# Second layer's experts: shared expert in pieces, one stage without loops, gates turned half a batch at a time

## The chip, the cores and the metric

The kernel runs on one core of a Trainium2 chip. TensorE (PE) multiplies, with weight loads beside it (PEld); VectorE (DVE), ScalarE (ACT) and GpSimd (POOL) work on rows; SyncE (SP) issues the transfers. The engines run side by side and are tied together by semaphores alone. The metric is the device time of one execution in microseconds (us).

## The reference

Four layers of attention or a scan, each followed by a feed-forward part, on 4 x 1024 rows of 128 float32 numbers. The change touches the second layer's feed-forward part:

```python
h = _layernorm(x, axis=-1) * (1 + cb) + sb              # per batch
xf = h.reshape(-1, 128)                                 # S = 4096 rows
scores = softmax(xf @ gate_weight.T, axis=-1).T         # 8 experts x 4096
vals, idx = top_k(scores.reshape(-1), 2 * S)            # the best 8192 of all
gate = zeros((8, S)).at[idx // S, idx % S].add(vals)
h1 = gelu(einsum('sd,edf->esf', xf, W1) + b1)           # f = 512
y = einsum('esf,efd->esd', h1, W2) + b2
out = einsum('es,esd->sd', gate, y)
shared = gelu(xf @ Ws1 + bs1) @ Ws2 + bs2               # a ninth expert for all rows
x = x + gb * (out + shared)
```

The best 8192 scores are found by a threshold that is built bit by bit in 30 steps: each step counts how many scores reach the candidate.

## The kernel before

`moe_global` (L1752) does this in two blocks, "gates" and then "experts", with a barrier between. Rows lie in 32 tiles of 128, eight to a batch; a chunk is half a batch, 512 rows (`NCH` = 2 in a batch).

**Gates.** A loop over four batches (L1774, L1810, L1879). DVE takes the statistics of a batch (`ln_vector_normalise`: statistics L102, aggregation L108, scaling L114), POOL the power between them (L121, L123), PE transposes eight tiles into `ps_t` (L130), DVE modulates them into `hid` (L139) and copies that to `g_hT` (L1816), PE makes the logits (L1780), DVE keeps them in `sc` (L1818). After the loop: softmax with the Exp on ACT (L1823 to L1829, L1875), and the search (L1839 to L1850). In a step DVE compares and counts (L1840), PE sums the counts over partitions with a matmul by ones (L1785), DVE makes `inc` (L1845), the next candidate `cand` (L1847) and the threshold so far, `thr` (L1850), one after the other. Then ties are ranked (L1852 to L1864, totals by PE in L1788 to L1790), the gates are written (L1866), and all 32 tiles of gates are turned by PE (L1796) and copied to `gateT` (L1870).

**Experts.** A second loop over the batches (L1893, L1901, L1909), each turn 18 units: two chunks by nine experts, the shared one first (`units`, e = 0). A unit is "hidden", four float32 matmuls of 512 columns (L1148), Gelu on ACT (L1181), and "product", 16 matmuls of 128 columns into one of two buffers `ps_y` (L1158). Every float32 matmul shows as two records. PE's order in a loop turn is: hidden of the next unit, then product of this one. The biases b2 enter as a matmul of nine rows, one behind each quarter of the shared unit's product (L1891). DVE adds each product to `acc`, weighted by the gate (L1202), and after nine units does the residual (L1215, L1220). A loop turn begins with a DVE copy of the batch's turned gates to `gT` (L1902), for which PE waits (L1894).

After the stage the block "recycle" clears semaphores, and the weights of the last two layers are loaded.

Of the kernel before, what the change touches and what calls it, by code (L numbers as in the profile page):

```python
# [17 lines left out]
ds = bass.ds  # L18
# [1733 lines left out]
def moe_global(nc, t):  # L1752

    F, NF = 512, 4
    NE = EXPERTS + 1

    units = [(c, e) for c in range(NCH) for e in range(NE)]
    E8 = EXPERTS  # L1760
    BITS = 30
    with ExitStack() as ctx:
# [5 lines left out]
                tot=([P, E8 * NTILES], F32), room=([P, 1], F32), ones256=([P, E8 * NTILES], F32))  # L1768
        open_sems(nc, ctx, t, "moe1_", FFN_SEMS + " lg_ps lg_done v mm gate_tr gate_ready s_exp m1")
        with nc.Block("gates") as block:  # L1770
            @block.tensor
            def _(pe):
                await_loads(pe, t, "gwT")
                with pe.Fori(0, B) as b:  # L1774
                    ln_tensor_transpose(nc, pe, t, b)
                    pe.wait_ge(t.hT_ready, b * NCH + NCH)
                    for c in range(NCH):
                        for j in range(4):
                            k = c * 4 + j
                            mm = nc.tensor.matmul(t.ps_o[0][:, k * E8:(k + 1) * E8], t.hid[:, 0, c, j * P:(j + 1) * P],  # L1780
                                                  t.gwT[:, :], start=True, stop=True)
                    mm.then_inc(t.lg_ps, 1)
                for i in range(BITS):
                    pe.wait_ge(t.v, 7 + 3 * i)
                    nc.tensor.matmul(t.ps_o[1][:, 0:2], t.ones[:, :], t.cnt[:, :], start=True, stop=True).then_inc(t.mm, 1)  # L1785
                V = 7 + 3 * BITS
                pe.wait_ge(t.v, V + 1)
                nc.tensor.matmul(t.ps_o[1][:, 0:2], t.ones[:, :], t.cnt[:, :], start=True, stop=True)  # L1788
                nc.tensor.matmul(t.ps_s[0][:, 0:E8 * NTILES], t.tri[:, :], t.flag[:, :], start=True, stop=True)
                nc.tensor.matmul(t.ps_s[1][:, 0:E8 * NTILES], t.ones[:, :], t.flag[:, :], start=True, stop=True)\  # L1790
                    .then_inc(t.mm, 1)
                pe.wait_ge(t.gate_ready, 1)
                for k in range(NTILES):
                    if k % 4 == 0 and k >= 8:
                        pe.wait_ge(t.m1, k // 4 - 1)
                    mm = nc.tensor.transpose(t.ps_t[k // 4 % 2][0:NE, (k % 4) * P:(k % 4 + 1) * P], t.gate[:, k, :],  # L1796
                                             t.ident[:, :])
                    if k % 4 == 3:
                        mm.then_inc(t.gate_tr, 1)

            @block.vector
            def _(dve):
                n = [0]

                def does(ins):

                    n[0] += 1
                    ins.then_inc(t.v, 1)
                    dve.wait_ge(t.v, n[0])
                with dve.Fori(0, B) as b:  # L1810
                    ln_vector_normalise(nc, dve, t, b)

                    ln_vector_modulate(nc, dve, t, b, 1, CB, SB, [t.hid[:, 0, c, :] for c in range(NCH)])
                    for c in range(NCH):
                        dve.wait_ge(t.hT_ready, b * NCH + (c + 1))
                        nc.vector.tensor_copy(t.g_hT[:, ds(b * T + c * CHUNK, CHUNK)], t.hid[:, 0, c, :]).then_inc(t.h_done, 1)  # L1816
                    dve.wait_ge(t.lg_ps, b + 1)
                    nc.vector.tensor_copy(t.sc[:, ds(b * NT, NT), :],  # L1818
                                          t.ps_o[0][:, 0:NT * E8].rearrange("p (j e) -> p j e", e=E8)).then_inc(t.lg_done, 1)
                dve.wait_ge(t.lg_done, B)  # L1820
                dve.wait_ge(t.h_done, B * NCH)

                does(nc.vector.tensor_reduce(t.sc_mx[:, :], t.sc[:, :, :], AX, ALU.max))  # L1823
                does(nc.vector.tensor_tensor(t.sc[:, :, :], t.sc[:, :, :], bc_last(t.sc_mx[:, :], E8), ALU.subtract))
                dve.wait_ge(t.s_exp, 1)
# [5 lines left out]
                does(nc.vector.memset(t.cnt[:, :], 0.0))  # L1831
                flat = t.sc_e[:, :, :].rearrange("p e n -> p (e n)")
                nc.vector.memset(t.ones256[:, :], 1.0).then_inc(t.act_done, 1)
                nc.vector.memset(t.thr[:, :], 0).then_inc(t.act_done, 1)
                nc.vector.memset(t.cand[:, :], 1 << (BITS - 1)).then_inc(t.act_done, 1)
                dve.wait_ge(t.act_done, 3)
                for i in range(BITS):
                    bit = 1 << (BITS - 1 - i)

                    does(nc.vector.tensor_scalar(t.flag[:, :], flat, t.cand[:, :].bitcast(F32), None, ALU.is_ge, ALU.add,  # L1840
                                                 accum_out=t.cnt[:, 0:1]))
                    assert n[0] == 7 + 3 * i
                    dve.wait_ge(t.mm, i + 1)

                    does(nc.vector.tensor_scalar(t.inc[:, :], t.ps_o[1][:, 0:1], float(TOPK_ALL), float(bit),  # L1845
                                                 ALU.is_ge, ALU.mult))
                    nc.vector.scalar_tensor_tensor(out=t.cand[:, :], in0=t.inc[:, :], scalar=bit >> 1, in1=t.thr[:, :],  # L1847
                                                   op0=ALU.bitwise_or, op1=ALU.bitwise_or).then_inc(t.y_done, 1)
                    dve.wait_ge(t.y_done, i + 1)
                    does(nc.vector.tensor_tensor(t.thr[:, :], t.inc[:, :], t.thr[:, :], ALU.bitwise_or))  # L1850
                thr = t.thr[:, :].bitcast(F32)
                does(nc.vector.tensor_scalar(t.rank[:, :], flat, thr, None, ALU.is_gt, ALU.add, accum_out=t.cnt[:, 0:1]))  # L1852
                does(nc.vector.tensor_scalar(t.flag[:, :], flat, thr, None, ALU.is_equal))
                assert n[0] == 8 + 3 * BITS
                dve.wait_ge(t.mm, BITS + 1)

                does(nc.vector.tensor_scalar(t.room[:, :], t.ps_o[1][:, 0:1], -1.0, float(TOPK_ALL), ALU.mult, ALU.add))
                does(nc.vector.tensor_copy(t.tot[:, :], t.ps_s[1][:, 0:E8 * NTILES]))
                does(nc.vector.tensor_tensor_scan(t.ones256[:, :], t.ones256[:, :], t.tot[:, :], 0.0, ALU.mult, ALU.add))
                does(nc.vector.tensor_tensor(t.tot[:, :], t.ones256[:, :], t.tot[:, :], ALU.subtract))  # L1860
                does(nc.vector.tensor_tensor(t.tot[:, :], t.ps_s[0][:, 0:E8 * NTILES], t.tot[:, :], ALU.add))
# [3 lines left out]
                does(nc.vector.memset(t.gate[:, :, 0:1], 1.0))  # L1865
                nc.vector.tensor_tensor(t.gate[:, :, 1:NE], t.rank[:, :].rearrange("p (e n) -> p n e", e=E8),  # L1866
                                        t.sc_e[:, :, :].rearrange("p e n -> p n e"), ALU.mult).then_inc(t.gate_ready, 1)
                for k in range(NTILES // 4):
                    dve.wait_ge(t.gate_tr, k + 1)
                    nc.vector.tensor_copy(t.gateT[:, k * CHUNK:(k + 1) * CHUNK], t.ps_t[k % 2][0:NE, :]).then_inc(t.m1, 1)  # L1870

            @block.scalar
            def _(act):
                act.wait_ge(t.v, 2)
                nc.scalar.activation(t.sc[:, :, :], t.sc[:, :, :], ACT.Exp).then_inc(t.s_exp, 1)  # L1875

            @block.gpsimd
            def _(pool):
                with pool.Fori(0, B) as b:  # L1879
                    ln_pool_rstd(nc, pool, t, b)  # L1880

        open_sems(nc, ctx, t, "moe1b_", "h_done act_done y_done acc_done gated_done x_done gT_here")
        open_sb(nc, ctx, t, gT=([NE, T], F32), e_hT=([P, T], F32), gb=([P, NT, NE], F32))
        with nc.Block("experts") as block:
            @block.tensor
            def _(pe):
                await_loads(pe, t, "f1_w1 f1_w2 b2_rows")

                def biases(c, j, out):

                    return nc.tensor.matmul(out, t.gT[:, c * CHUNK + j * P:c * CHUNK + (j + 1) * P], t.b2_rows[:, :],  # L1891
                                            start=False, stop=True)
                with pe.Fori(0, B) as b:  # L1893
                    pe.wait_ge(t.gT_here, b + 1)  # L1894
                    experts_tensor(nc, pe, t, b, lambda e, f: t.f1_w1[:, e, f * P:(f + 1) * P],
                                   lambda e, f: t.f1_w2[:, e, f, :],
                                   lambda c: t.g_hT[:, ds(b * T + c * CHUNK, CHUNK)], NF, units, biases)

            @block.vector
            def _(dve):  # L1900
                with dve.Fori(0, B) as b:  # L1901
                    nc.vector.tensor_copy(t.gT[:, :], t.gateT[:, ds(b * T, T)]).then_inc(t.gT_here, 1)  # L1902
                    experts_vector(nc, dve, t, b, units, lambda b, c, j, e: None if e == 0 else
                                   t.gate[:, ds(b * NT + (4 * c + j), 1), e:e + 1].rearrange("p a e -> p (a e)"), 1, NE)

            @block.scalar
            def _(act):
                await_loads(act, t, "b1_cols")
# [459 lines left out]
```

## Time and profile before

| | us |
|---|---|
| median of 3 runs | 4553.99 (4552.72 to 4554.21) |
| profiled execution | 4555.21 |
| its span | 4553.1 |
| PE busy in the span | 4068.2 (89%) |
| DVE, ACT busy | 2696.5 (59%), 2634.8 (58%) |

The stage of the change lies between about 1425 and 2100 us of the span. The profile gives, for each engine, the records of its instructions with start and length; the timeline lists them in order and says, in brackets, how long the engine had been idle and what released it.
### The profile page before, as it was taken

The numbers are of one execution on the slowest core, as the hardware profiler recorded it, in microseconds if no ns is written. First come the engines' busy times: TensorE is split into PE (matmuls) and PEld (weight loads), VectorE is DVE, ScalarE is ACT, GpSimd is POOL, SyncE is SP. The second block draws the span as 40 slices with busy tenths as digits, with TensorE's granted clock in tenths as the row PEclk, the third lists the DMA queues.
The fourth block names the chain that finished last, engine by engine and source line by source line (L and its number), as shares of the span: only waits on it lengthen the run. The fifth ranks groups of instructions, "written<-read, shape, count | busy, mean of one in ns | idle before, by whom it ended". The sixth has DMA issues, their size and how long they took to land. (4 is left out here: it accounts for less than half of the span.)

```text
span 4553.1 us, 84110 instructions
## 1 busy us (share of the span) xinstructions
PE 4068.2 (89%) x30810; PEld 2681.1 (59%) x30810; DVE 2696.5 (59%) x9137; ACT 2634.8 (58%) x5867; POOL 284.7 (6%) x328
## 2 busy tenths in 40 slices
PE   6989999987965599997999999999849999999997
PEld 4565655655743467665666665666535565655655
DVE  5656666654444311113776767767677767677676
ACT  1868777782342133333776767767417767677674
POOL 0111111110031000000000000000120000000000
PEclk7999999998987699998999999999969999999998
DMA  2000000001000000000000000000000000000000
GB/s 72 2 2 2 2 2 2 2 2 48 1 1 0 1 1 0 0 0 20 8 6 7 8 6 6 6 6 8 1 2 8 8 6 6 6 8 6 6 8 19
DMA packets 22108, 34.92 MB, mean 8 GB/s; under 512 B 4313, under 2 KB 18530, under 8 KB 21218
## 3 DMA queue, kind: packets, MB, share of 16 engines
q1 hardware_dynamic: 21730, 29.94, 2.1%
q8 instruction: 229, 3.75, 0.3%
q14 instruction: 149, 1.22, 0.1%
HBM read 27.84 MB, written 2.10 MB: 7 GB/s over the span
## 5 line engine op out<-in xcount | busy, mean ns | idle before, releaser
L574 ACT COPY pT_L<-ps_t 128x512 f32<-128x512 f32 (+1 forms) x1280 | 644.2, 547 | 634.8 <-PE ps_t L375 630.1
L566 ACT ACTIVATE sc_L<-sc_L,low_L 128x128 f32<-128x128 f32 (+7 forms) x1024 | 797.2, 780 | 22.9 <-DVE low_L L473 19.4
L375 PE MATMUL ps_t<-ident,sc_L 128*128 128x128 f32 x4608 | 661.7, 280 | 36.7 <-DVE sc_L L483 18.4
L375 PEld LDWEIGHTS ps_t<-ident,sc_L 128*128 128x128 f32 x4608 | 504.1, 141 | 292.5 <-issue 185.3
L364 PE MATMUL ps_s<-kT_L,qT_L 64*128 64x512 f32 (+3 forms) x3072 | 645.1, 522 | 4.2 <-DVE sc_L L467 1.7
L388 PE MATMUL ps_o<-pT_L,vv_L 128*64 128x256 f32 (+1 forms) x5120 | 554.5, 363 | 5.0 <-DVE oT_L L487 5.0
L483 DVE TENSOR_SCALAR sc_L<-sc_L,rinv_L 128x128 f32<-128x128 f32 (+7 forms) x1024 | 486.0, 517 | 18.3
L388 PEld LDWEIGHTS ps_o<-pT_L,vv_L 128*64 128x64 f32 x5120 | 347.8, 137 | 235.4 <-issue 41.8
L1158 PEld LDWEIGHTS ps_o<-f_w,hid_F 128*128 128x128 f32 x3328 | 393.2, 192 | 65.2 <-issue 59.3
L364 PEld LDWEIGHTS ps_s<-kT_L,qT_L 64*128 64x128 f32 x3072 | 249.3, 185 | 290.3 <-issue 171.3
L467 DVE TENSOR_SCALAR_CACHE_REDUCE sc_L<-ps_s 128x512 f32<-128x512 f32 x512 | 332.2, 686 | 129.2 <-PE ps_s L364 129.2
L473 DVE CUSTOM_DVE_ANT_0 sc_L<-ps_s,mask_L 128x128 f32<-128x128 f32 (+3 forms) x512 | 230.4, 488 | 297.5 <-PE ps_s L364 297.5
L1031 ACT ACTIVATE sc_L<-sc_L,low_L 128x896 f32<-128x896 f32 (+7 forms) x512 | 398.9, 790 | 1.9 <-DVE low_L L927 1.9
L1158 PE MATMUL ps_o<-f_w,hid_F 128*128 128x128 f32 x3328 | 398.9, 276 | 0.3 <-ACT hid_F L1181 0.3
L1181 ACT ACTIVATE hid_F<-ps_s,b_cols 128x512 f32<-128x512 f32 x288 | 197.9, 687 | 335.7 <-PE ps_s L1148 335.7
L1202 DVE SCALAR_TENSOR_TENSOR acc_F<-ps_o,gate,acc_F 128x128 f32<-128x128 f32 x256 | 72.7, 344 | 367.2 <-PE ps_o L1158 366.7
L473 DVE CUSTOM_DVE_ANT_0 sc_L<-ps_s,mask_L,low_L 128x128 f32<-128x128 f32 (+3 forms) x512 | 261.1, 547 | 39.5 <-DVE sc_L L467 39.5
L1148 PE MATMUL ps_s<-g_hT,f_w 128*128 x576 | 266.1, 607 | 14.9 <-DVE gT L1902 14.9
L1039 ACT COPY pT_L<-ps_t 128x512 f32<-128x512 f32 x384 | 217.5, 602 | 106.3 <-PE ps_t L818 104.9
L345 PE MATMUL ps_o<-hT_L,wbuf_L 128*128 128x512 f32 x432 | 225.8, 604 | 12.4 <-DVE vv_L L493 12.4
L818 PE MATMUL ps_t<-ident,sc_L 128*128 128x128 f32 x1536 | 222.7, 280 | 10.8 <-ACT qT_L L1048 4.8
L808 PE MATMUL ps_s<-kT_L,qT_L 32*128 32x512 f32 (+3 forms) x1536 | 184.0, 549 | 43.4 <-DVE low_L L927 37.6
(330 smaller groups left out, 5164.2 us busy)
## 6 DMA issues: line engine op xcount, KB each, us to landing
wbuf_L<-in_wqkv SPq DMA_DIRECT2D x64, 192.0 KB, 2.3
f_w<-in_f_w SPq DMA_DIRECT2D x2, 2304.0 KB, 11.0
f_w<-in_f_w SPq DMA_DIRECT2D x2, 1024.0 KB, 7.1
out_x<-x SPq DMA_DIRECT2D x4, 512.0 KB, 3.2
wmod<-in_wmod SPq DMA_DIRECT2D x1, 1536.0 KB, 6.6
w_out<-in_w_out SPq DMA_DIRECT2D x2, 512.0 KB, 4.3
cos<-in_cos SPq DMA_DIRECT2D x1, 512.0 KB, 5.3
sin<-in_sin SPq DMA_DIRECT2D x1, 512.0 KB, 6.3
```

Of the source, the lines that this page charges most:

```text
L345: mm = nc.tensor.matmul(ps, t.wbuf[:, w:w + C], t.hT[:, c * CHUNK:(c + 1) * CHUNK], start=True, stop=True)
L364: mm = nc.tensor.matmul(SCORES[c % 2][h][:, 0:k1 - k0], t.qT[half(h), side, i * P:(i + 1) * P], t.kT[half(h), kv_side(n), k0:k1], start=Tr ...
L375: mm = nc.tensor.transpose(TURNED[c % 2][:, (q * H + h) * P:(q * H + h + 1) * P], t.sc[:, i % SLOTS, h, (k + q) * P:(k + q + 1) * P], t.id ...
L388: mm = nc.tensor.matmul(VALUES[half(h), q0:2 * P], t.vv[:, kv_side(n), k, half(h)], t.pT[:, j % 2, k * H + h, q0:2 * P], start=(k == 0), s ...
L467: nc.vector.tensor_scalar(out, src, 0.0, 3e38, ALU.add, ALU.min, accum_out=t.low0[:, r:r + 1])\
L473: nc.vector.tensor_tensor_reduce(out, src, t.mask[:, CHUNK - (k1 - k0):CHUNK], 1.0, before, ALU.add, ALU.min, t.low[:, r:r + 1]).then_inc( ...
L483: nc.vector.tensor_scalar(row, row, t.rinv[:, at0 + h:at0 + h + 1], None, ALU.mult).then_inc(t.norm_done, 1)
L566: nc.scalar.activation(t.sc[:, i % SLOTS, h, 0:w], t.sc[:, i % SLOTS, h, 0:w], ACT.Exp, bias=t.low[:, r:r + 1], scale=-1.0, accum_out=t.rs ...
L574: nc.scalar.copy(t.pT[:, i // 2 % 2, k * H:(k + m) * H, (i % 2) * P:(i % 2 + 1) * P], TURNED[c % 2][:, 0:m * H * P].rearrange("p (j c) -> ...
L1031: nc.scalar.activation(row(i, h, 0, w), row(i, h, 0, w), ACT.Exp, bias=t.low[:, r:r + 1], scale=-1.0, accum_out=t.rsum[:, r:r + 1])\
L1148: nc.tensor.matmul(t.ps_h[i % 4], w1(e, f), hT(c), start=True, stop=True).then_inc(t.h_done, 1)
L1158: mm = nc.tensor.matmul(t.ps_y[u % 2][:, j * C:(j + 1) * C], t.hid[:, u % 2, f, j * P:(j + 1) * P], w2(e, f), start=(f == 0), stop=(f == n ...
```

## The change

- One block instead of two, and no loops: all batches are written out, so every wait has a constant.
- Batch b+1's statistics and aggregation stand on DVE ahead of batch b's modulation; modulation writes `g_hT` directly, and the copy L1816 goes.
- The shared expert leaves the unit list, which has 64 units now. Its work, eight chunks of hidden and product, is cut into 64 pieces (one hidden matmul, or one quarter product) on PE: five behind the logits of each of the first three batches (two ahead of the next transposes, three behind), nine behind the fourth, 34 behind the 30 count matmuls, six behind the totals. Gelu goes to `hid`, and ACT copies each finished chunk from PSUM to a new buffer `base`.
- ACT's Exp stands in its order between the shared Gelus of chunk 2 and the copy of chunk 1.
- In the search `thr` of step i is computed behind the count of step i + 1, under semaphores of its own; the constants are filled while ACT does the Exp.
- Gates are turned four tiles at a time, for chunk 0 ahead of the first product, for each other chunk behind the product of expert 6 of the chunk before. Biases are four matmuls in a row for a chunk, into `ps_t`; DVE begins a chunk with one addition of biases and `base` into `acc`.
- The semaphores of the stage are 31 instead of 28.

```diff
-    units = [(c, e) for c in range(NCH) for e in range(NE)]
+    NC = B * NCH
+    units = [(c, e) for c in range(NC) for e in range(1, NE)]
+    PIECES = 2 * NC * NF
+    NORM_PIECES, SOFTMAX_PIECES, TAIL_PIECES = 19, 5, 6
...
+        LOGITS, SHARED_Y, COUNT, TOTALS = t.ps_o[0], t.ps_o[1], t.ps_t[0], t.ps_t[1]
...
+                def shared_hidden(c, f):
+                    i = c * NF + f
+                    if f == 0:
+                        pe.wait_ge(t.hT_ready, c + 1)
+                    if i >= 4:
+                        pe.wait_ge(t.sh_act, i - 3)
+                    nc.tensor.matmul(t.ps_h[f], t.f1_w1[:, 0, f * P:(f + 1) * P], t.g_hT[:, c * CHUNK:(c + 1) * CHUNK],
+                                     start=True, stop=True).then_inc(t.sh_h, 1)
+
+                def shared_product(c, j):
+                    if j == 0:
+                        pe.wait_ge(t.sh_act, (c + 1) * NF)
+                        if c:
+                            pe.wait_ge(t.sh_out, c)
+                    for f in range(NF):
+                        mm = nc.tensor.matmul(SHARED_Y[:, j * C:(j + 1) * C], t.hid[:, c % 2, f, j * P:(j + 1) * P],
+                                              t.f1_w2[:, 0, f, :], start=(f == 0), stop=(f == NF - 1))
...
+                def biases(c):
+                    pe.wait_ge(t.gateT_done, c + 1)
+                    for j in range(4):
+                        k = c * CHUNK + j * P
+                        mm = nc.tensor.matmul(t.ps_t[c % 2][:, j * C:(j + 1) * C], t.gateT[:, k:k + P], t.b2_rows[:, :],
+                                              start=True, stop=True)
...
+                for b in range(B):
+                    logits(b)
+                    if b + 1 < B:
+                        pieces(k, k + 2)
+                        ln_tensor_transpose(nc, pe, t, b + 1)
+                        pieces(k + 2, k + 5)
+                        k += 5
+                pieces(k, NORM_PIECES + SOFTMAX_PIECES)
...
                 for i in range(BITS):
...
+                    pe.wait_ge(t.counted, i + 1)
+                    nc.tensor.matmul(COUNT[:, 0:2], t.ones[:, :], t.cnt[:, :], start=True, stop=True).then_inc(t.mm, 1)
+                    pieces(k + inside * i // BITS, k + inside * (i + 1) // BITS)
...
+                pieces(PIECES - TAIL_PIECES, PIECES)
+                hidden(0)
+                for u in range(NU):
+                    c, e = units[u]
+                    if u + 1 < NU:
+                        hidden(u + 1)
+                    if u == 0:
+                        turn_gates(0)
+                    product(u)
+                    if u == 0:
+                        biases(0)
+                    if e == E8 - 2 and c + 1 < NC:
+                        turn_gates(c + 1)
+                    if e == E8 and c + 1 < NC:
+                        biases(c + 1)
...
+                ln_vector_normalise(nc, dve, t, 0)
+                for b in range(B):
+                    if b + 1 < B:
+                        ln_vector_stats(nc, t, b + 1)
+                        ln_vector_aggregate(nc, dve, t, b + 1)
+                    modulate(b)
+                    if b + 1 < B:
+                        ln_vector_scale(nc, dve, t, b + 1)
+                    scores(b)
...
+                    if i:
+                        raise_threshold(i - 1)
                     dve.wait_ge(t.mm, i + 1)
...
+                def begin(c):
+                    dve.wait_ge(t.bias_ps, c + 1)
+                    dve.wait_ge(t.sh_out, c + 1)
+                    nc.vector.tensor_tensor(t.acc[:, :, :], t.ps_t[c % 2].rearrange("p (j c) -> p j c", c=C),
+                                            t.base[:, 4 * c:4 * c + 4, :], ALU.add).then_inc(t.begun, 1)
...
+                shared_gelu(0)
+                for c in range(NC):
+                    if c + 1 < NC:
+                        shared_gelu(c + 1)
+                    if c == 1:
+                        act.wait_ge(t.v, 2)
+                        nc.scalar.activation(t.sc[:, :, :], t.sc[:, :, :], ACT.Exp).then_inc(t.s_exp, 1)
+                    shared_out(c)
```

## Rows read from the trace of the kernel before

**Rows 1.** The page, its head: span of the profiled execution.

```profile
span 4553.1 us, 84110 instructions
```

**Rows 2.** Windows: length; PE, PEld, DVE, ACT, POOL busy us (instructions); clock, DMA.

```profile
1425.40:1478.20 52.80, 22.88 (x96) 19.67 (x96) 27.75 (x117) 0.00 (x0) 7.62 (x8) 0.53 0.00 0
...
1481.60:1536.40 54.80, 17.61 (x60) 15.03 (x60) 28.91 (x152) 0.00 (x0) 0.00 (x0) 0.50 0.00 0
1552.50:2097.00 544.50, 531.42 (x2944) 381.11 (x2944) 90.36 (x301) 202.12 (x292) 0.00 (x0) 0.99 0.00 0
```

**Rows 3.** Timeline, second norm cycle: start, us, engine, line, operation [idle before].

```profile
1439.12 1.64 DVE L102 BATCH_NORM_STATS2 ln_st_F<-x 128x6 f32 x8 [0.36 <-issue]
1440.91 0.64 DVE L108 BATCH_NORM_AGGREGATE ln_mv_F<-ln_st_F 128x2 f32<-128x6 f32 x8 [0.15 <-DVE ln_st_F L102]
...
1443.77 2.14 DVE L114 TENSOR_SCALAR xn_F<-x,ln_mv_F,ln_rs_F 128x128 f32 x8 [2.22 <-POOL ln_rs_F L123]
...
1444.94 2.14 PE L130 MATMUL ps_t<-ident,xn_F 128*128 128x128 f32 x8 [6.55 <-DVE xn_F L114]
...
1446.27 1.66 DVE L139 TENSOR_SCALAR hid_F<-ps_t,modT 128x512 f32<-128x512 f32 x2 [0.36 <-PE ps_t L130]
...
1447.99 3.58 PE L1780 MATMUL ps_o<-gwT,hid_F 128*128 128x8 f32 x16 [0.91 <-DVE hid_F L139]
```

**Rows 4.** Timeline, one step of the threshold search.

```profile
1500.44 0.59 PE L1785 MATMUL ps_o<-cnt,ones 128*128 128x2 f32 x2 [1.24 <-DVE flag L1840]
1501.14 0.16 DVE L1845 TENSOR_SCALAR inc<-ps_o 128x1 int32<-128x1 f32 x1 [0.75 <-PE ps_o L1785]
...
1501.52 0.16 DVE L1850 TENSOR_TENSOR thr<-inc,thr 128x1 int32<-128x1 int32 x1
1501.72 0.48 DVE L1840 TENSOR_SCALAR_CACHE_REDUCE flag<-sc_e,cand 128x256 f32<-128x256 f32 x1
...
1502.26 0.59 PE L1785 MATMUL ps_o<-cnt,ones 128*128 128x2 f32 x2 [1.23 <-DVE flag L1840]
```

**Rows 5.** Timeline, from the totals to the turned gates.

```profile
1539.92 0.16 DVE L1857 TENSOR_SCALAR room<-ps_o 128x1 f32<-128x1 f32 x1 [2.67 <-PE ps_s L1790]
...
1544.04 5.05 PE L1796 MATMUL ps_t<-ident,gate 128*9 128x128 f32 x24 [4.23 <-DVE gate L1866]
...
1549.25 1.22 PE L1796 MATMUL ps_t<-ident,gate 128*9 128x128 f32 x8 [0.16 <-DVE gateT L1870]
```

**Rows 6.** Timeline, experts: a quarter product, a bias pair, one whole unit.

```profile
1560.89 1.16 PE L1158 MATMUL ps_o<-f_w,hid_F 128*128 128x128 f32 x8
...
1561.97 0.48 PE L1891 MATMUL ps_o<-b_rows,gT 9*128 9x128 f32 x2
...
1562.39 1.16 PE L1158 MATMUL ps_o<-f_w,hid_F 128*128 128x128 f32 x8
...
1572.50 3.60 PE L1148 MATMUL ps_s<-g_hT,f_w 128*128 x8
...
1575.94 3.73 PE L1158 MATMUL ps_o<-f_w,hid_F 128*128 128x128 f32 x32
...
1579.51 3.60 PE L1148 MATMUL ps_s<-g_hT,f_w 128*128 x8
```

**Rows 7.** Timeline, first hidden matmuls of the second batch.

```profile
1688.10 8.82 PE L1148 MATMUL ps_s<-g_hT,f_w 128*128 x16 [4.33 <-DVE gT L1902]
```

**Rows 8.** Windows elsewhere: before and after a fall, and under gate transposes.

```profile
981.00:984.40 3.40, 1.59 (x20) 1.00 (x18) 2.80 (x14) 3.38 (x8) 0.46 (x1) 1.00 0.00 0
985.00:988.20 3.20, 3.20 (x43) 1.97 (x36) 2.20 (x7) 0.50 (x2) 0.00 (x0) 0.50 0.01 3
1547.00:1550.50 3.50, 3.29 (x20) 1.37 (x18) 3.15 (x5) 0.00 (x0) 0.00 (x0) 0.83 0.00 0
```

**Rows 9.** Timeline, ACT's table load as the experts begin.

```profile
1551.63 1.28 ACT L1181 ACT_TABLE_LOAD   x1 [72.09 <-PEq L1770]
```

**Rows 10.** Windows, 40 us of the first layer's experts, written out.

```profile
1250.00:1290.00 40.00, 40.00 (x233) 29.37 (x233) 13.88 (x47) 13.30 (x23) 0.00 (x0) 1.00 0.00 1
```

More of the change, by code:

```diff
@@ L1771, in _, with logits @@
+        LOGITS, SHARED_Y, COUNT, TOTALS = t.ps_o[0], t.ps_o[1], t.ps_t[0], t.ps_t[1]
+        with nc.Block("experts") as block:
             @block.tensor
             def _(pe):
-                await_loads(pe, t, "gwT")
-                with pe.Fori(0, B) as b:
-                    ln_tensor_transpose(nc, pe, t, b)
+                def logits(b):
                     pe.wait_ge(t.hT_ready, b * NCH + NCH)
[L1777 to L1781, printed above, removed]
-                    mm.then_inc(t.lg_ps, 1)
@@ L1790, in _ @@
-                nc.tensor.matmul(t.ps_s[1][:, 0:E8 * NTILES], t.ones[:, :], t.flag[:, :], start=True, stop=True)\
-                    .then_inc(t.mm, 1)
[L1792 to L1799, printed above, removed]
+                    if b:
+                        pe.wait_ge(t.lg_done, b)
@@ new lines, in pieces, with hidden @@
+                def pieces(k0, k1):
+                    for k in range(k0, k1):
+                        m = k // NF
+                        if m == 0:
+                            shared_hidden(0, k % NF)
+                        elif m % 2 and m < 2 * NC - 1:
+                            shared_hidden((m + 1) // 2, k % NF)
+                        else:
+                            shared_product(m // 2 - 1 if m < 2 * NC - 1 else NC - 1, k % NF)
+                def hidden(u):
+                    c, e = units[u]
+                    for f in range(NF):
+                        i = u * NF + f
+                        if i >= 4:
+                            pe.wait_ge(t.act_done, i - 3)
+                        else:
+                            pe.wait_ge(t.sh_act, (NC - 1) * NF + f + 1)
+                        nc.tensor.matmul(t.ps_h[f], t.f1_w1[:, e, f * P:(f + 1) * P], t.g_hT[:, c * CHUNK:(c + 1) * CHUNK],
+                                         start=True, stop=True).then_inc(t.h_done, 1)
@@ new lines, in product @@
+                def product(u):
+                    c, e = units[u]
+                    pe.wait_ge(t.act_done, (u + 1) * NF)
+                    if u >= 2:
+                        pe.wait_ge(t.acc_done, (u - 1) * 4)
+                    elif u == 1:
+                        pe.wait_ge(t.sh_out, NC)
+                    else:
+                        pe.wait_ge(t.lg_done, B)
+                    for j in range(4):
+                        for f in range(NF):
+                            mm = nc.tensor.matmul(t.ps_y[u % 2][:, j * C:(j + 1) * C], t.hid[:, u % 2, f, j * P:(j + 1) * P],
+                                                  t.f1_w2[:, e, f, :], start=(f == 0), stop=(f == NF - 1))
+                    mm.then_inc(t.y_done, 1)
@@ new lines, in _ @@
+                keep_turned(0)
+                for u, (c, e) in enumerate(units):
+                    if e == 1:
+                        begin(c)
+                    dve.wait_ge(t.y_done, u + 1)
+                    for j in range(4):
+                        k = 4 * c + j
+                        if e > 1:
+                            dve.wait_ge(t.acc_done, (u - 1) * 4 + (j + 1))
+                        nc.vector.scalar_tensor_tensor(out=t.acc[:, j, :], in0=t.ps_y[u % 2][:, j * C:(j + 1) * C],
+                                                       scalar=t.gate[:, k, e:e + 1], in1=t.acc[:, j, :],
+                                                       op0=ALU.mult, op1=ALU.add).then_inc(t.acc_done, 1)
+                    if e == E8 - 1 and c + 1 < NC:
+                        keep_turned(c + 1)
+                    if e == E8:
+                        residual(c)
@@ L1884, in moe_global @@
[L1884 to L1908, printed above, removed]
-                with act.Fori(0, B) as b:
-                    experts_scalar(nc, act, t, b, NF, units, ACT.Gelu_apprx_tanh,
-                                   lambda e, f: t.b1_cols[:, e * NF + f:e * NF + f + 1])
```

132 lines of the change are left out of this document (86 added, 46 removed).

## Prediction, before the changed kernel ran

> **What bounds the kernel now.** I read the page first, for the span [rows 1], then a table of busy times by stretch of the second layer's experts, which the diff rewrites [rows 2], then the order of time inside each stretch. I laid the ends of the stretches at the first norm (1425.4), the last scores (1478.2), the first and the last search step (1481.6, 1536.4), the first hidden matmul (1552.5) and the end of the last product on TensorE (PE, 2097.0). The three long ones have different limits. In the norms (52.8 us) PE is busy 22.88 us at clock 0.53, in the threshold search (54.8 us) 17.61 us at clock 0.50: there a chain passes from engine to engine and PE mostly waits. In the experts (544.5 us) PE is busy 531.42 us at clock 0.99 [rows 2]: PE is the limit, and only less PE work, or the holes in it, is worth anything. So the question for every edit is which of these it touches.
>
> One norm cycle is 13.2 us (52.8 / 4): statistics 1.64 and aggregation 0.64 on VectorE (DVE), a wait of 2.22 for POOL, scaling 2.14, eight transposes 2.14, modulation 1.66, and sixteen logits passes 3.58, all in a row [rows 3]. One search step is 1.82 us, from one count matmul to the next [rows 4]: 0.70 from the count's start on PE to `inc`, 0.38 to `thr` with `cand` halfway, 0.20 to the next count on DVE, 0.54 from there to PE. In the experts a unit (one expert, 512 rows) takes 7.01 us: hidden 3.44, product 3.57 [rows 6], 72 times. Between two batches PE idles 4.33 us behind the residual and the copy `gT`, and then runs slowly: sixteen passes of the hidden kind take 8.82 us where 16 x 0.43 = 6.9 is the usual [rows 6, 7].
>
> **Norms.** The DVE copy of the modulated half (L1816) goes. Batch b+1's statistics and aggregation now stand ahead of batch b's modulation, so POOL's power runs beside it; the price is paid once, at the start: about 1.64 + 0.15 + 0.64 less a wait of 0.4 = 2.1 us more before the first logits [rows 3]. These used to end at 1438.4 (one cycle of 13.2 before 1447.99 + 3.58 = 1451.6), so now 1440.5. After them a cycle holds on PE: logits, two pieces of the shared expert, transposes, three pieces. A piece is a quarter of a hidden or product half unit: 3.44 / 4 = 0.86 us at the full clock (2.4 GHz), 1.72 at half (1.2 GHz) [rows 6]. So a cycle of PE is 3.58 + 2.14 + 5 x 1.72 = 14.3 us at half [rows 3], and half of it, 7.2, at full. DVE needs about 1.64 + 0.64 + 1.66 + 2.14 + 0.6 of gaps = 6.7, so PE stays the later. PE is now busy without a hole from 1437 on. Elsewhere such a stretch brings the clock back: after the batch boundary it came back within the 8.82 us above [rows 7], and under the gate transposes alone it rose inside 1547 to 1550.5 (0.83 on average) [rows 8]. I take 5.5 us at half, 2.8 lost: the fourth logits end at 1440.5 + 3 x 7.2 + 2.8 = 1464.9. Bounds: no loss (1462.1), all at half (1483.4).
>
> **Softmax.** Nine more pieces stand on PE ahead of the first count: 9 x 0.86 = 7.7 us. DVE's own path there is the 3.4 us between the two stretches [rows 2], plus a table load on ScalarE (ACT), 1.28 us [rows 9], since ACT now runs Gelu before the Exp and Gelu again after it, plus up to 0.9 for the Gelu of piece 15 that stands before the Exp in ACT's order: 5.6. The pieces hide it and are themselves the later by 2.1. First count on PE: 1472.6. (Before, 1482.2: first step 1481.6 plus 0.54.)
>
> **Search.** `thr` moves behind the count, into the time in which DVE waits for PE: 0.20 less. Behind each count matmul stands one piece, in four steps of 30 two (34 in all). At the full clock the 0.70 on PE shrinks; it lies between half, 0.35, and 0.70, and I take 0.5, since part of it is the way to DVE, which doesn't follow PE's clock. Step: 0.5 + 0.19 + 0.20 + 0.54 = 1.43 (1.28 to 1.63). PE needs 0.3 + 0.86 = 1.16 in a step, so a piece fits; with two, 0.3 + 1.72 = 2.02. Sum: 26 x 1.43 + 4 x 2.02 = 45.3 us, against 54.8. At half PE would be the limit: 34 x 1.72 + 30 x 0.5 = 73.5 us. The waits for ACT inside pieces cost nothing: a Gelu is 0.69 us (202.12 / 292 [rows 2]), and the next piece that needs one comes a step or more later.
>
> **From search to experts.** From the last count 2.1 us of DVE (inc, cand, thr, flag, rank) to the totals matmuls; DVE waited 2.67 for them at half [rows 5], I put 1.3. Then PE has six pieces (5.2) and two hidden units (6.9) to do, 12.1 us, before it asks for the gates; DVE needs 1544.04 - 1539.92 = 4.1 for them [rows 5]. So the gate arithmetic, the eight turned blocks in a row, eight copies, the block change and `gT`, all that lay between the totals and 1552.5, are hidden. First expert unit: 1472.6 + 45.3 - 1.4 + 2.1 + 1.3 + 5.2 = 1525.1. Before 1552.5: **27.4 us** won in front, though an eighth of the units was done in that time.
>
> **Experts.** 64 units instead of 72: 64 x 7.01 = 448.6 us. Written without a loop they should keep this pace: the first layer's experts are written out for all batches, and in 40 us PE does 233 matmuls of its units of 4 + 16, so 3.43 us for a unit of half this size [rows 10]. The three holes (3 x 4.3 idle, about 2 each of slow clock) go: the next half batch's hidden is already queued, and DVE, busy 90.36 of 544.5 us [rows 2], does its sums, the residual and the step that begins the next sum beside the 7 us of the next unit, with two buffers `ps_y`. Gates are turned four blocks at a time on PE, on the path: eight took 1.22 us at the full clock [rows 5], so 0.61 and a little for the change of shape, 0.8 each, 6.4 in all (bounds 3.6, no overhead, and 8.8). Biases: before, each one added 1.50 - 3.57 / 4 = 0.61 us to a quarter product [rows 6], 32 times 19.5. Of that 0.21 is streaming of two passes; the rest is entry, and weights that are not hidden. Four in a row pay the entry once: I put 4 x 0.42 + 0.2 = 1.9, since a bias itself filled 0.42 of its quarter, and 15.2 in all. Bounds: 4 x 0.21 + 0.4 = 1.25 (10.0) and nothing saved (19.5). The Trainium skill, TensorEngine Tiling (Array Packing), Key Properties, says that a change of tiling mode drains the engine; by it only the way in and the way out cost, 10.0 in all and a total 5 us less than mine; the 0.61 in this trace fits a drain but doesn't tell it from unhidden weights. Sum: 448.6 + 6.4 + 15.2 = 470.2, so the last product ends at 1525.1 + 470.2 = 1995.3, against 2097.0: **101.7 us**. The residual behind it stays. The semaphores to clear afterwards are 31 in this stage instead of 28; no row prices one, I take nothing, and under a microsecond as the bound. The shared expert's sums leave PSUM by eight ACT copies, at a time when ACT did nothing [rows 2].
>
> **How the numbers follow.** The profiled execution took 4555.2 us, its span was 4553.1, and the median of the runs shown is 4554.0, 1.2 lower. 4555.2 - 101.7 = 4453.5, so 4452.3 as a median; I give **4452**.
>
> **Rivals.** *(A) The clock doesn't hold.* If PE isn't busy enough between counts, it falls back to 0.50. For it: between 981 and 984.4 PE was busy 1.59 of 3.40 us, and from 985 on the clock was at half [rows 8]; for a search step I expect 1.16 of 1.43 on PE. Against it: at half the pieces alone fill PE, so it is dense again and should rise. All of norms, softmax and search at half costs 18.5 + 7.7 + 28.2 = 54.4: 4506, still faster. Half of the search at half, the likelier form: 14 more, norms 6 more: 4472. Chance 0.15. The Trainium skill, TensorE: Matmul & The Clock Gate, Part 4, says that transposes don't count as busy for the clock; by that the norms would stay at half longer and A would be likelier; here the clock rose under the gate transposes with nothing else on PE [rows 8], so the trace contradicts it. *(B) The half-batch boundary still stalls PE*: DVE's order (last sums, residual, begin) or the wait for turned gates is late, and all seven boundaries keep some 4 us as the three did: 4452 + 28 = 4480. Against it: a whole unit of slack. 0.05. *(C) Biases and gates at their low bounds, PE's latency at 0.35*: 4452 - 5 - 3 - 4 = 4440. For it: four equal shapes in a row; against it, the 0.42 that one bias filled by itself [rows 6]. 0.15. (The drain rule cited above would give the first of these terms.) *(D) Slower*: the written-out stream on PE isn't supplied fast enough, in all 64 units. It decides from 101.7 / 64 = 1.6 us a unit, a pace of 8.6 instead of 7.01; at 9 us the time would be 4452 + 127 = 4579. [rows 10] speak against it. 0.02. *(E) Nothing of it*: the front is PE-bound at half and units lose what is won: 4550, 0.02.
>
> The forecast has 0.61. Its own spread, by the bounds of biases (-5, +4), gates (-3, +2), step (-4, +6) and first rise of the clock (-3, +10), is 4440 to 4465; taking in the mild form of A, the range is **4438 to 4474**. A measurement of this kernel can tell about 0.2%, 9 us, from no change: faster 0.95, within 0.02, slower 0.03.
>
> **What would show it.** Norms and softmax: four logits groups about 7 us apart after the first, clock 1.0 from about 1446, the first count near 1473. Search: step 1.4 us, clock 1.0, `thr` inside DVE's wait for PE. Then no hole on PE from the totals to the last product, first expert hidden near 1525, a unit at 7.0, turned gates under 1 us and four biases near 1.9. Wrong would be clock 0.5 anywhere after 1450, PE waiting for ACT or DVE in the experts, or a unit above 7.1.

## The result and the profile after

The changed kernel takes **4442.3 us** (median of 4 runs, 4440.1 to 4446.5) against 4554.1 beside it (4 runs): ratio 0.9753, 95% interval 0.9741 to 0.9764. The forecast was 4452 with a range of 4438 to 4474; it lies 10 us above the median. The profiled execution took 4441.8 us, its span was 4439.6, 113.5 shorter than before [rows 1].

The code ahead of this stage didn't change, but between profiled executions its start moves by several us (1420.2 to 1428.6 in the profiles below). So a single profile is best read by the length of the stage, from the first statistics to the end of the last residual: 673.8 before (1425.95 to 2099.76), **563.6** after (1424.65 to 1988.29), 110.2 less. Of the 113.5 only 3.3 lie elsewhere. The first statistics and the last residual, before and after (columns as in [rows 3]):

```profile
1425.95 1.64 DVE L102 BATCH_NORM_STATS2 ln_st_F<-x 128x6 f32 x8 [0.53 <-PEq L1388]
...
2099.07 0.69 DVE L1220 TENSOR_TENSOR x<-x,acc_F 128x512 f32 x1
```

```profile
1424.65 1.64 DVE L102 BATCH_NORM_STATS2 ln_st_F<-x 128x6 f32<-128x128 f32 x8 [0.32 <-PEq L1388]
...
1987.60 0.69 DVE L1999 TENSOR_TENSOR x<-x,acc_F 128x512 f32<-128x512 f32 x1
```

A stage length has a spread of its own: the clock does not rise equally early in the norms. Among the profiles below whose norms are those of the changed kernel, the first count stands 45.97 to 45.98 us behind the start of the stage in four (the changed kernel, `biases_apart`, `search_half`, `thr_wait_late`) and 44.57 to 44.62 in three (`thr_back`, `thr_twice`, `search_bare`). Over the 6 us that begin 15.35 us into the stage the granted clock was 0.60 in the four and 0.83 to 0.84 in the three. So 1.4 us between two stage lengths can come from the start alone.

The page of after, its head:

```profile
span 4439.6 us, 82837 instructions
```

Windows of the stage, laid at the first norm, the return of the clock, the first search steps, the way into the experts and the end of the stage (columns as in [rows 2]):

```profile
1425.50:1440.00 14.50, 6.80 (x26) 5.67 (x27) 10.45 (x54) 0.00 (x0) 3.81 (x4) 0.57 0.00 1
1440.00:1446.00 6.00, 6.00 (x15) 3.20 (x15) 3.90 (x19) 3.14 (x4) 1.90 (x2) 0.60 0.02 4
1446.00:1473.00 27.00, 27.00 (x173) 20.99 (x171) 13.53 (x56) 12.85 (x19) 1.91 (x2) 1.00 0.00 1
1473.00:1520.00 47.00, 44.33 (x243) 29.44 (x242) 27.79 (x150) 13.92 (x21) 0.00 (x0) 1.00 0.00 1
1520.00:1990.00 470.00, 465.67 (x2688) 340.46 (x2686) 94.59 (x291) 176.49 (x257) 0.00 (x0) 1.00 0.00 1
```

Before, PE had 22.88 of 52.80 and 17.61 of 54.80 us to do in norms and search, at clock 0.53 and 0.50 [rows 2]. Now, from 1440 to the last product, it idles 2.67 us in all by its records (47.00 - 44.33; the 4.33 missing in the last window lie behind the last product, which ends at 1985.68), at full clock from 1446 on. The ends of PE's records are modelled, so a busy PE may still have room. There is no hole left in the experts.

The timeline of the norms, one search step, the way into the experts, the turned gates of one chunk, its biases, and the last product (columns as in [rows 3]; other engines left out in part):

```profile
1435.25 3.58 PE L1786 MATMUL ps_o<-gwT,g_hT 128*128 128x8 f32 x16 [2.64 <-DVE g_hT L139]
...
1453.94 1.85 PE L1786 MATMUL ps_o<-gwT,g_hT 128*128 128x8 f32 x16
...
1460.97 1.85 PE L1786 MATMUL ps_o<-gwT,g_hT 128*128 128x8 f32 x16
...
1470.62 0.28 PE L1878 MATMUL ps_t<-cnt,ones 128*128 128x2 f32 x2
...
1471.87 0.38 PE L1878 MATMUL ps_t<-cnt,ones 128*128 128x2 f32 x2
1472.11 1.14 PE L1805 MATMUL ps_o<-f_w,hid_F 128*128 128x128 f32 x8
1472.37 0.16 DVE L1956 TENSOR_SCALAR inc<-ps_t 128x1 int32<-128x1 f32 x1 [0.48 <-PE ps_t L1878]
...
1472.76 0.48 DVE L1951 TENSOR_SCALAR_CACHE_REDUCE flag<-sc_e,cand 128x256 f32<-128x256 f32 x1
1473.16 0.15 DVE L1946 TENSOR_TENSOR thr<-inc,thr 128x1 int32<-128x1 int32 x1
1473.30 0.38 PE L1878 MATMUL ps_t<-cnt,ones 128*128 128x2 f32 x2
...
1515.91 0.28 PE L1881 MATMUL ps_t<-cnt,ones 128*128 128x2 f32 x2
1517.00 1.95 PE L1805 MATMUL ps_o<-f_w,hid_F 128*128 128x128 f32 x16
1519.71 3.81 PE L1805 MATMUL ps_o<-f_w,hid_F 128*128 128x128 f32 x32 [0.77 <-ACT base L2029]
1523.36 7.03 PE L1829 MATMUL ps_s<-g_hT,f_w 128*128 128x512 f32 x16
...
1570.55 0.60 PE L1852 MATMUL ps_t<-ident,gate 128*9 128x128 f32 x4
1570.99 3.60 PE L1829 MATMUL ps_s<-g_hT,f_w 128*128 128x512 f32 x8
...
1577.99 3.60 PE L1829 MATMUL ps_s<-g_hT,f_w 128*128 128x512 f32 x8
1581.43 3.73 PE L1843 MATMUL ps_o<-f_w,hid_F 128*128 128x128 f32 x32
1585.10 1.15 PE L1859 MATMUL ps_t<-b_rows,gateT 9*128 9x128 f32 x8
1586.18 3.70 PE L1829 MATMUL ps_s<-g_hT,f_w 128*128 128x512 f32 x8
1589.72 3.73 PE L1843 MATMUL ps_o<-f_w,hid_F 128*128 128x128 f32 x32
...
1978.37 7.31 PE L1843 MATMUL ps_o<-f_w,hid_F 128*128 128x128 f32 x64
```

Logits every 7.03 us (13.2 before, [rows 3]). A step 1.43 from count to count (1.82, [rows 4]); `thr` runs in DVE's wait; a piece fills PE behind the count. First hidden matmul of the experts at 1523.36 instead of 1552.52. A unit 7.00 (1570.99 to 1577.99), as before [rows 6]; turned gates hold PE 0.44 (1570.55 to 1570.99), four biases 1.08 (1585.10 to 1586.18). Around the biases the product ahead takes 3.67 (1581.43 to 1585.10) where 3.57 is the usual [rows 6], and the hidden matmuls behind 3.54 (1586.18 to 1589.72) where 3.44 is (1577.99 to 1581.43).

### The profile page after: what moved, and what is told of

It reads as the page before. It is cut to its first block and busy times, and to the rows that moved or that the text cites. A ratio compares the mean times of both kernels' runs of the same rounds, so it can differ in the third digit from the quotient of the medians.

```text
span 4439.6 us, 82837 instructions
## 1 busy us (share of the span) xinstructions
PE 4032.2 (91%) x30810; PEld 2657.7 (60%) x30810; DVE 2685.9 (60%) x9101; ACT 2637.9 (59%) x5874; POOL 284.8 (6%) x328
## 5 line engine op out<-in xcount | busy, mean ns | idle before, releaser
L1181 ACT ACTIVATE hid_F<-ps_s,b_cols 128x512 f32<-128x512 f32 x256 | 175.9, 687 | 279.2 <-PE ps_s L1829 272.3
L1843 PEld LDWEIGHTS ps_o<-f_w,hid_F 128*128 128x128 f32 x2048 | 238.5, 192 | 29.7 <-issue 29.7
L1843 PE MATMUL ps_o<-f_w,hid_F 128*128 128x128 f32 x2048 | 238.8, 275 | 0.0
L1829 PE MATMUL ps_s<-g_hT,f_w 128*128 128x512 f32 x512 | 231.0, 594 | 0.0
```

Of the source, the lines that this page charges most:

```text
L1829: nc.tensor.matmul(t.ps_h[f], t.f1_w1[:, e, f * P:(f + 1) * P], t.g_hT[:, c * CHUNK:(c + 1) * CHUNK], start=True, stop=True).then_inc(t.h_ ...
L1843: mm = nc.tensor.matmul(t.ps_y[u % 2][:, j * C:(j + 1) * C], t.hid[:, u % 2, f, j * P:(j + 1) * P], t.f1_w2[:, e, f, :], start=(f == 0), s ...
```

## Experiments

All stage lengths below are measured as above; "search" is the time from the first count matmul to the totals, 45.29 in the changed kernel (1470.62 to 1515.91).

### What the cover is worth: no pieces until the totals

"Cover" is the work of the shared expert that PE does while the norms, the softmax and the search run on the other engines. Edit: the three calls `pieces(...)` in norms and softmax and the one in the search go, the Exp stands first in ACT's order, and behind the totals:

```diff
-                pieces(PIECES - TAIL_PIECES, PIECES)
+                pieces(0, PIECES)
```

> The changed kernel with all 64 pieces of the shared expert behind the totals, none in norms, softmax and search; ACT does the Exp first. Everything else as in the changed kernel. Theory: the cover is real and PE's time in front was free: norms at half clock with a cycle of 8.3 us (modulation, logits, scores, statistics in a row), search step 1.63, first count 2.5 us earlier than in the changed kernel, search 3.6 longer, totals 1.2 longer, then 64 x 0.86 = 55 and 2 to 3 of waits and slow clock instead of 6.4: stage 563.6 + 54 = 617. Rival: the pieces delay the chain of norms and search by nearly what they save, so without them the front is much shorter: stage 563.6 + 10.

Measured: 615.6, so the place of the shared expert is worth **52.0 us**, nearly half of the change. Timeline of PE in this kernel, second to fourth logits, two counts:

```profile
1441.20 3.58 PE L1786 MATMUL ps_o<-gwT,g_hT 128*128 128x8 f32 x16 [2.27 <-DVE g_hT L139]
...
1448.86 3.58 PE L1786 MATMUL ps_o<-gwT,g_hT 128*128 128x8 f32 x16 [2.27 <-DVE g_hT L139]
...
1455.14 3.58 PE L1786 MATMUL ps_o<-gwT,g_hT 128*128 128x8 f32 x16 [0.90 <-DVE g_hT L139]
...
1464.09 0.59 PE L1872 MATMUL ps_t<-cnt,ones 128*128 128x2 f32 x2 [0.97 <-DVE flag L1944]
1465.72 0.59 PE L1872 MATMUL ps_t<-cnt,ones 128*128 128x2 f32 x2 [1.05 <-DVE flag L1944]
```

The norm cycle is 7.66 here (7.03 with the pieces, 13.2 before), though the clock reads 0.50 over 1428 to 1463: most of the shorter cycle comes from DVE's new order and the copy that went, not from the clock. The fourth logits end 35.8 us after the stage began (1422.94 to 1458.72), 51.9 before: 16.1 for these two edits. The fourth logits before:

```profile
1474.22 3.58 PE L1780 MATMUL ps_o<-gwT,hid_F 128*128 128x8 f32 x16 [0.91 <-DVE hid_F L139]
```

### What loops and the boundary cost: the kernel before, with its experts written out

```diff
-                with pe.Fori(0, B) as b:
-                    pe.wait_ge(t.gT_here, b + 1)
+                for b in range(B):
...
-                with dve.Fori(0, B) as b:
-                    nc.vector.tensor_copy(t.gT[:, :], t.gateT[:, ds(b * T, T)]).then_inc(t.gT_here, 1)
+                for b in range(B):
```

> The kernel before with one part of the change alone: the experts block is written out for the four batches, and PE reads the turned gates in place, without the copy gT. Shared expert, biases, norms and search as before. Stage before 673.8 us from the first statistics to the last residual. Theory: the three holes between batches (4.4 each), the slow clock behind them (6.4 in all) and the first copy (0.8) go, and a unit keeps 7.01: stage 673.8 - 20.4 = 653.4. Rival: written-out code costs PE as much a unit as the holes did, or the hole comes back as a wait of the first product of a batch for DVE's residual: stage 665 to 674.

Measured: 652.6, **21.2 less** than before. At the boundary between the first two batches, where [rows 7] show 4.33 us of idle and 8.82 of slow passes:

```profile
1674.73 7.31 PE L1158 MATMUL ps_o<-f_w,hid_F 128*128 128x128 f32 x64
1681.87 7.03 PE L1148 MATMUL ps_s<-g_hT,f_w 128*128 128x512 f32 x16
```

Straight on, at the full pace. This also settles rival D: 72 units in straight-line code run no slower than in a loop.

### Does the clock need a piece in every step?

Two kernels: none in the search (40 behind the totals), and one in every second step (19 moved behind the totals):

```diff
-                    pieces(k + inside * i // BITS, k + inside * (i + 1) // BITS)
+                    pieces(k + i // 2, k + (i + 1) // 2)
```

> The changed kernel with no pieces behind the counts: the 34 stand with the other six behind the totals. Theory: with PE idle the clock falls to 0.50 a few us into the search and the count's part of the step goes back to 0.70: step 1.63, search 48.9 instead of 45.3; then 34 x 0.86 = 29.2 more behind the totals and some 1.7 at half clock: stage 563.6 + 34 = 598. Rival: the step was shortened by the moved threshold alone and PE's clock has no part in it: step 1.43, search 43, stage 590.

> The changed kernel with one piece behind every second count only, 15 of the 34; the other 19 stand with the six behind the totals. This asks how much work holds the clock. Theory: it holds at 1.00, all 30 steps are 1.43, search 42.9; 19 x 0.86 = 16.3 behind the totals; stage 563.6 - 2.4 + 16.3 = 577.5. Rival: it falls to 0.50; steps with a piece take 1.72 + 0.5 = 2.2, those without 1.63, search 57.5, and the work behind the totals starts at half: stage 563.6 + 12.2 + 16.3 + 1.7 = 594.

Measured: 598.5 and 592.2. Windows of the second (columns as in [rows 2]), then two steps of its PE in the timeline:

```profile
1466.00:1471.00 5.00, 4.03 (x17) 2.27 (x16) 1.74 (x10) 3.94 (x6) 0.00 (x0) 1.00 0.00 0
1471.00:1476.00 5.00, 2.98 (x19) 2.61 (x17) 3.06 (x18) 0.00 (x0) 0.00 (x0) 0.77 0.00 0
1476.00:1481.00 5.00, 3.84 (x17) 3.76 (x18) 2.23 (x16) 0.00 (x0) 0.00 (x0) 0.50 0.00 0
1481.00:1526.00 45.00, 33.17 (x103) 24.26 (x103) 20.19 (x114) 5.98 (x9) 0.00 (x0) 0.50 0.00 1
```

```profile
1501.34 0.43 PE L1878 MATMUL ps_t<-cnt,ones 128*128 128x2 f32 x2
1502.81 0.59 PE L1878 MATMUL ps_t<-cnt,ones 128*128 128x2 f32 x2 [1.04 <-DVE flag L1951]
1503.26 2.05 PE L1805 MATMUL ps_o<-f_w,hid_F 128*128 128x128 f32 x8
1505.11 0.43 PE L1878 MATMUL ps_t<-cnt,ones 128*128 128x2 f32 x2
```

The clock falls a few steps into the search and reads 0.50 from 1476 to its end. Without pieces it falls too, and reads 0.50 over 1476 to 1526; a step there takes 1.62 (counts at 1500.96 and 1502.58), so the clock has its part in the step, and the rival of that run falls. With every second step covered, a piece at this clock takes 1.85 and makes its step 2.30 long (1502.81 to 1505.11), the bare step takes 1.47. The run without pieces had the quicker start (1.4 us, see above); with an equal start the whole search cover is worth 36.3 us (598.5 + 1.4 - 563.6), and half of it buys back 7.7 (598.5 + 1.4 - 592.2), about a fifth. Rival A's mechanism is real: with one piece in each step the clock stayed at 1.00, with one in every second it fell. What lies between the two wasn't tried.

### The price of a bias between wide matmuls

For the seven later chunks, each of the four biases stands behind a quarter of the product of expert 8 again:

```diff
+                        if behind is not None:
+                            bias(behind, j)
...
-                    if e == E8 and c + 1 < NC:
-                        biases(c + 1)
```

> The changed kernel with the four biases of the seven later half batches no longer in a row: one stands behind each quarter of the product of expert 8 of the half batch before. In the changed kernel four in a row take about 1.18 us of PE. Theory: the price is the way into and out of the nine-row shape, so each bias alone costs the 0.61 it cost in the kernel before, 2.44 for four: 7 x 1.26 = +8.8, stage 572.4 instead of 563.6. Rival: the price is in the nine-row weights of each bias, or in the accumulation into the product's own sum that is gone now: then apart costs what a row costs, stage 563.6 to 565.

Measured: 571.7, **8.1 more**. Timeline of PE:

```profile
1583.02 1.16 PE L1843 MATMUL ps_o<-f_w,hid_F 128*128 128x128 f32 x8
1584.11 0.48 PE L1862 MATMUL ps_t<-b_rows,gateT 9*128 9x128 f32 x2
1584.52 1.16 PE L1843 MATMUL ps_o<-f_w,hid_F 128*128 128x128 f32 x8
```

A quarter every 1.50 us, so 0.61 a bias, as in [rows 6]. Four in a row take 1.08 by themselves and 0.1 more in the matmuls on each side, 1.28 in all. With 0.21 of streaming for each bias, one alone pays 0.40 on top and a group of four 0.44: the price is the way in and out of the nine-row shape, and a group pays it once. By these prices the seven chunks differ by 7 x (4 x 0.61 - 1.28) = 8.1, as measured. The biases add to no product's sum here and still cost 0.61, so the accumulation of the rival isn't it. The Trainium skill, TensorEngine Tiling (Array Packing), Key Properties, says that a change of tiling mode drains the engine. A price that a group pays once agrees with it, though no row says which mode a matmul had, so what makes the price isn't shown. This is the term in which the prediction put its own reading above that rule.

### Why a step shortened by less than `thr` takes

`thr` took 0.20 of the chain. With it put back,

```diff
-                    if i:
-                        raise_threshold(i - 1)
                     dve.wait_ge(t.mm, i + 1)
...
                     dve.wait_ge(t.cand_done, i + 1)
+                    raise_threshold(i)
```

> The changed kernel with one edit undone: the threshold so far is computed again ahead of the next count, in DVE's chain. In the changed kernel a search step with one piece is 1.43 us and the stage, from its first statistics to its last residual, 563.6. Theory: the step is DVE's and PE's chain and not PE's work (0.22 + 0.86 = 1.1 us), so it becomes 1.62 in the 26 steps with one piece, the four with two stay near 2.0: search +5.1, stage 568.7. Rival: the piece sets the step, and the threshold was hidden anyway: step 1.43, stage unchanged within 1 us.

Measured: stage 565.2, search 48.16 (1470.73 to 1518.89), step 1.54. So 2.9 us are `thr`'s in the search (in the stage 1.4 of that is offset by the quicker start), not 5: a step grew by 0.11 only. In its timeline `inc` comes 0.42 after the count matmul began, 0.50 in the changed kernel:

```profile
1500.86 0.38 PE L1878 MATMUL ps_t<-cnt,ones 128*128 128x2 f32 x2 [0.20 <-DVE flag L1951]
...
1501.28 0.16 DVE L1954 TENSOR_SCALAR inc<-ps_t 128x1 int32<-128x1 f32 x1 [0.48 <-PE ps_t L1878]
```

Two kernels look for these 0.08: one computes `thr` twice in the wait, the other lets DVE wait for `thr` only ahead of `cand`, with two columns of `inc` in turn:

```diff
 thr_twice
+                    for r in range(2):
+                        nc.vector.tensor_tensor(t.thr[:, :], t.inc[:, :], t.thr[:, :], ALU.bitwise_or).then_inc(t.thr_done, 1)
+                        dve.wait_ge(t.thr_done, 2 * i + r + 1)
 thr_wait_late
-                    dve.wait_ge(t.thr_done, i + 1)
...
+                    if i:
+                        dve.wait_ge(t.thr_done, i)
                     nc.vector.scalar_tensor_tensor(out=t.cand[:, :], in0=inc, scalar=bit >> 1, in1=t.thr[:, :],
```

> Why did a step shorten by 0.11 us instead of 0.20 when thr left DVE's chain? In the changed kernel inc starts 0.48 us after the end of thr (1471.88 to 1472.37), in the kernel with thr back in the chain 0.48 after the end of the count (1500.80 to 1501.28), though the count matmul began 0.50 and 0.42 before inc. Here thr is computed twice behind the count (the second time changes nothing in it). Theory: DVE itself needs 0.48 from the end of its last instruction to the first one behind a wait, so what stands in the wait is not free; then inc comes 0.20 later, a step takes 1.63 and the search from the first count matmul to the totals 45.3 + 25 x 0.20 = 50.3. Rival: PE's result sets inc (0.50 from the count matmul's start) and DVE has room in the wait; a step stays at 1.43 and the search at 45.3.

> Here thr stands behind the count as in the changed kernel, but DVE waits for its end only ahead of cand, with two buffers for inc, so between thr and the wait for PE there is no wait of DVE for itself. If that own wait makes the delay, inc starts 0.42 after the count matmul as in the kernel with thr in the chain, a step takes 1.35 and the search 45.3 - 25 x 0.08 = 43.3. If the delay counts from the end of thr whatever stands between, or PE's result sets inc, the step stays at 1.43 and the search at 45.3; the run with thr computed twice tells these two apart.

Timeline of the first, then of the second:

```profile
1501.17 0.38 PE L1878 MATMUL ps_t<-cnt,ones 128*128 128x2 f32 x2
1501.67 0.16 DVE L1957 TENSOR_SCALAR inc<-ps_t 128x1 int32<-128x1 f32 x1 [0.28 <-PE ps_t L1878]
```

```profile
1501.05 0.38 PE L1878 MATMUL ps_t<-cnt,ones 128*128 128x2 f32 x2
1501.47 0.16 DVE L1956 TENSOR_SCALAR inc<-ps_t 128x1 int32<-128x1 f32 x1 [0.40 <-PE ps_t L1878]
```

With `thr` twice, `inc` still comes at 0.50 and the search takes 45.09 (1473.21 to 1518.30): DVE had room, and my theory of a fixed time behind its last instruction falls. With the wait moved, `inc` comes at 0.42 and the search takes **43.10** (1470.17 to 1513.27), as put on record. So `thr` itself is free; the wait for it, standing next to the wait for PE, costs 0.08 a step (the two columns of `inc` came with the moved wait and weren't tried alone). Why two waits ahead of one instruction cost more than one, no row shows. The stage took 561.5; the execution took 4444.7 in its one run, which is within the spread of the changed kernel.

### Finer pieces

Pieces cut in two, 42 halves ahead of the search instead of 24 whole ones, two or three a step, and the last eight behind the first hidden unit:

```diff
+                    h = CHUNK // 2
+                    mm = nc.tensor.matmul(t.ps_h[f][:, s * h:(s + 1) * h], t.f1_w1[:, 0, f * P:(f + 1) * P],
...
-                pieces(PIECES - TAIL_PIECES, PIECES)
+                pieces(k + inside, 2 * PIECES - 8)
                 hidden(0)
+                pieces(2 * PIECES - 8, 2 * PIECES)
```

> The changed kernel with finer pieces: 128 halves (256 columns of a hidden matmul, or two of the four terms of a quarter product), 30 in the norms, 12 in the softmax instead of 18, 75 in the search (two or three a step), 11 behind the totals with the first expert's hidden ahead of the last eight. Theory: the first count comes 2.2 us earlier, as the pieces ahead of it no longer last longer than the softmax; steps are 1.43 and 1.53 in turn, search 44.4 instead of 45.3; behind the totals 4.7 instead of 6.4: 4.8 us faster than the changed kernel, stage 558.8. Rival: shorter passes and twice the weight loads on PE, or more waits on ACT, eat it: stage 563 to 567.

Measured: stage 561.5 (2.2 less), 4440.8 us (median of 5 runs), ratio 0.9749, interval 0.9736 to 0.9762: not told apart from the changed kernel. The first count came 2.2 earlier within the stage (43.78 us behind its start, with the clock at 0.60 over the same 6 us as in the changed kernel). But the search kept 45.11, and a new wait of 1.26 stands on PE, since the Gelus of expert 1 queue behind the last shared copy on ACT:

```profile
1518.85 0.59 ACT L2034 COPY base<-ps_o 128x512 f32<-128x512 f32 x1 [6.42 <-PE ps_o L1808]
...
1520.07 3.70 PE L1833 MATMUL ps_s<-g_hT,f_w 128*128 128x512 f32 x8 [1.26 <-ACT hid_F L1181]
```

Such shifts win little: by its records PE idles 2.67 us from 1440 on in the changed kernel. That isn't all the room there is, as the moved wait above took 2.2 us out of the search with the same work on PE. But either is less than a measurement of the whole can tell.

## Why the prediction held, and where it was off

**Where the 110.2 us went.** The cover is worth 52.0 and the written-out experts 21.2, each by its own run. The norms' new order gives 16.1 and the shorter step at half clock 5.7 (30 x (1.82 - 1.63)), read off the kernel without cover. Biases in a row give 9.3 (8.1 x 8 / 7, since the first chunk's stayed in a row). The gates give 9.4: 15.2 lay between totals and first hidden before (1537.31 to 1552.52), 2.3 do without cover (1512.14 to 1514.44), and 3.5 of turning are back on the path; this one is by difference, no run had it alone. Sum 113.7. The kernel without cover pays 3.0 for a slow start of its 64 pieces (9.19 instead of 7.0) and a wait of 0.77, which leaves 110.7. The first copy `gT` is counted twice, in the 21.2 and in the 9.4 (with the experts alone written out, the 15.2 are 14.3), and 0.6 between the fourth logits and the first count is in no term: 110.4 against 110.2. The terms come from single profiles and are no more exact than the stage lengths.

**Norms and softmax: right.** First logits ended at 1438.8 (1440.5 said; the stage began 1.3 earlier), the fourth at 1462.8 (1464.9), the first count stood at 1470.6 (1472.6); a cycle at the full clock took 7.03 (7.2). The clock was 0.60 on average between 1440 and 1446, so full for the last 1.2 us of it (0.60 = 0.50 + 0.50 x 1.2 / 6): 6.0 us at half behind the first logits, where I took 5.5.

**Search: right in sum, one step for another reason.** 1.43 a step was measured as said, and 45.29 to the totals, where 45.3 - 1.4 + 2.1 = 46.0 was said. The 0.50 that I took for PE's part "since part of it is the way to DVE" was made of 0.42 and 0.08 of DVE's own wait; the prediction counted `thr` as wholly gone.

**Totals to experts: 0.9 longer than said.** Totals 1.09 (1.3 said), but the six pieces 6.36 (5.2): the last shared product stands right behind the one before, in the same buffer, and waits 0.77 for ACT's copy. "The waits for ACT inside pieces cost nothing" looked at Gelu and not at the copy. The search and the norms, each 0.7 shorter than said, make up for it: first expert 1523.4, with 1525.1 said. Counted from the start of the stage, 28 us are won in front (27.4 said).

**Experts: the term that was mis-sized.** 462.3 (1523.36 to 1985.68) against 470.2. The units held 7.00. Gates cost 8 x 0.44 = 3.5, not 6.4: the change of shape that I added on top wasn't there for 128 rows. Biases cost 8 x 1.28 = 10.2, not 15.2: I took the 0.42 that one bias filled for its share in a row, but half of that was the way in and out. Streaming is 0.21, and only that repeats. These two are the whole difference, -2.9 and -5.0. Of the 11.7 us by which the forecast for the profiled execution (4453.5) was too long, 7.9 are these, 1.7 come from in front (1.3 of it the start of the stage), and 2 from behind the stage. The low bounds of both terms were in the range and carried by rival C with 0.15; it named 4440. So the measured 4442.3 lies near the low end of the range. The narrower spread, "4440 to 4465", isn't the sum of its bounds, which run from 4437 to 4474.

**Rivals.** A didn't happen, but its mechanism did in the half-covered search. What A would have cost in the changed kernel isn't measured: the 28.6 of that run (592.2 - 563.6) hold 16.3 for the 19 pieces that were moved (19 x 0.86), and my 20 for the mild form was for another case. B: PE has no stall at any of the seven boundaries. C came nearest to the time, by its first two terms. D and E are ruled out by the written-out experts and by the windows.

## What to carry to other kernels

Work for whose result nothing waits yet pays most where another engine's chain leaves TensorE waiting: here it filled the holes, and the clock stayed full for what stands around it. Spread it over every step; here half the cover won about a fifth. Put matmuls of an odd shape next to each other: the change of shape is paid once for a group. An instruction moved into a wait is free, but look where the wait for its result stands.

## What the runs showed of the hardware

- In the half-covered search the clock fell from 2.4 to 1.2 GHz without a long idle stretch, between pieces and gaps of about 1 us: it read 0.77 over 1471 to 1476, with PE busy 2.98 of 5.00 us, and 0.50 over 1481 to 1526, with 33.17 of 45.00 busy. In the changed kernel it rose inside 1440 to 1446 (0.60), when PE had been busy without a hole since 1435.25.
- A nine-row bias between wide matmuls costs 0.61 us, four in a row 1.28 (0.2 of it in the matmuls on either side); four turned blocks of 128 rows 0.44.
- In the search, two waits ahead of a DVE instruction, one of them for DVE's own result and over first, started it 0.08 us later than one (0.50 instead of 0.42 behind the count matmul).
- From a count matmul to DVE's reading of it: 0.69 us at half clock (1500.96 to 1501.65 without pieces), 0.42 to 0.50 at full.
